# Top-k cross attention of a two-layer transformer block: one software pipeline over three units, and row maxima split in two parts

## Chip, cores and metric

One core of one Trainium2 chip. The metric is the device time of one execution in microseconds (us), the median of the runs.

## What is computed

Two transformer layers over 2048 tokens of 256 channels, 16 heads of 16. Layer 0: window attention, a top-k cross attention against 1601 context tokens, a gated MLP. Layer 1: full self attention, cross attention against the 1601 context tokens, an MLP. The change lies mostly in the top-k cross attention:

```
scores = jnp.einsum('bqhd,bkhd->bhqk', q, k) / jnp.sqrt(jnp.float32(D)).astype(h.dtype)
top_s, top_i = jax.lax.top_k(scores, TOPK)
attn = jax.nn.softmax(top_s, axis=-1)
v_bh = jnp.transpose(v, (0, 2, 1, 3))
vg = jnp.take_along_axis(v_bh[:, :, None, :, :], top_i[..., None], axis=3)
o = jnp.einsum('bhqk,bhqkd->bqhd', attn, vg).reshape(B, L, C)
```

with TOPK = 16.

## The kernel before

Work runs in stages, each a block of instruction streams written out by hand for the five engines, with semaphores between them. An attention goes head by head; a head's 2048 queries are four chunks of QC = 512, and a chunk of a head is a unit, 64 in all. A unit has four tiles of 128 queries. The loop over heads is unrolled by two, so eight units are one turn.

A unit of the top-k attention (`attention(topk=True)`, line 681) goes in two passes. **First pass, queries on partitions.** TensorE computes the scores of a tile against all 1601 keys in four matmuls into PSUM banks 0 to 3 (`stage_a`, line 779). ScalarE copies them to SBUF (`copy`, line 913), which frees the banks for the next tile. VectorE scans each of 20 parts of a row for its eight largest (line 1008), and merges the 160 candidates to the top 16: `max`, `match_replace` of these eight, `max` again (lines 1014, 1018, 1024). The 16th is the threshold. From it comes a mark for every score below: VectorE makes them for tiles 0 and 2 (line 1050), ScalarE for tiles 1 and 3 (line 927). The largest of each row is negated (line 1035) and split into three bfloat16 parts by four small steps (`split_step`, line 498), which TensorE transposes (line 802), ScalarE copies out (line 911) and three DMAs of SyncE put into rows of the query stack (line 748).

**Second pass, keys on partitions.** For each of 13 blocks of 128 keys TensorE computes the transposed scores less the maximum, and subtracts the marks with four more matmuls (`stage_b`, lines 810 and 814); ScalarE takes the exponential (`prob`, line 935), and TensorE multiplies with the values and a column of ones (`values`, line 828). Sums go out through ScalarE (line 941), are transposed (line 839), added up, inverted and divided on VectorE (lines 1082, 1090, 1095). Two PSUM banks, 4 and 5, take the blocks in turn, so a block waits for the exponential two before it.

`select` (line 994) takes the tiles in pairs: 40 scans, then the merges of both, then a mark. `note_counts` and `note_edges` (lines 1053, 1061) keep, for a check after the attention, how many candidates reach the threshold (one operation a tile) and the largest of the last candidates of the parts; a unit whose count is not 16 is done again by `redo_selection`.

The order around the change is that of `emit` on each engine (lines 852, 953, 1119). While a unit's second pass runs, the first pass of the next is under way (LEAD = 1). On ScalarE the copies of the unit ahead stand among the 13 exponentials: tile 2 before them, tile 3 behind the second, and tiles 0 and 1 of the unit after that at the end, behind a mark and the last exponentials.

The other attentions have no copies: VectorE reduces the scores in PSUM to row maxima (line 992), `split_max` splits them into three parts, and the second pass is as above without marks.

## Time and profile before

| | |
|---|---|
| median of 3 runs | 4113.73 us |
| lowest and highest run | 4102.67 and 4122.03 us |
| the profiled execution's own time | 4101.27 us |
| its span, first to last instruction | 4099.6 us |
| TensorE (matmul) busy | 3393.2 us, 83% |
| VectorE busy | 2953.1 us, 72% |
| ScalarE busy | 2412.4 us, 59% |
| mean granted clock of TensorE | 0.875 of 2.4 GHz |

In the rows PE is TensorE, PEld its weight load, DVE VectorE, ACT ScalarE, POOL GpSimd, SP SyncE (SPq its queue of DMA issues). L919 is line 919 of the kernel. A share of busy time is a mean over stages with different limits. Matmuls are pipelined and their ends modelled, so a busy PE is not a PE at its peak.

### The profile page before, as it was taken

What the parts mean: (1) busy time and instruction counts of PE and PEld (TensorE: products, weight loads), DVE (VectorE), ACT (ScalarE), POOL (GpSimd) and SP (SyncE); (2) the same over time, 40 slices, a digit from 0 to 9 for tenths busy, and PEclk for the clock granted to TensorE, in tenths of its full rate; (3) what the DMA queues carried; (4) which work ended last, traced back from release to release, by engine and by line L of the source; (5) the groups of instructions that cost most, each with busy time, mean ns of one, the idle gap of its engine ahead of it and who ended that gap; (6) DMA issues with size and microseconds to landing.
All of it is one profiled execution on the core that took longest, in us unless ns stands there. A gap on an engine that the chain in (4) does not pass through costs nothing. (4 is left out here: it accounts for less than half of the span.)

```text
span 4099.6 us, 69298 instructions
## 1 busy us (share of the span) xinstructions
PE 3393.2 (83%) x18661; PEld 1458.3 (36%) x18662; DVE 2953.1 (72%) x10569; ACT 2412.4 (59%) x3825; POOL 103.3 (3%) x179
## 2 busy tenths in 40 slices
PE   6667677777777788775977999999997799999989
PEld 5454233333333333333543222322224233333346
DVE  3436789888889888895226888888876688888841
ACT  1322577777767766773112777777773466666641
POOL 0001000000000000001000000000001000000011
PEclk8657688888889877887997999999998899999989
DMA  3422000000000000000014000000002100000000
GB/s 138 152 74 98 27 8 14 10 8 9 8 9 8 9 16 8 8 1 32 0 41 135 13 17 16 16 16 16 16 9 98 34 15 14 21 14 14 14 1 21
DMA packets 87127, 120.78 MB, mean 29 GB/s; under 512 B 15120, under 2 KB 72474, under 8 KB 86300
## 3 DMA queue, kind: packets, MB, share of 16 engines
q1 hardware_dynamic: 81659, 111.51, 8.7%
q10 hardware_dynamic: 5152, 5.71, 0.4%
q8 instruction: 120, 1.97, 0.2%
q14 instruction: 196, 1.60, 0.1%
HBM read 66.70 MB, written 49.68 MB: 28 GB/s over the span
## 5 line engine op out<-in xcount | busy, mean ns | idle before, releaser
L935 ACT ACTIVATE work<-ps 128x512 f32<-128x512 f32 (+1 forms) x2688 | 1524.2, 596 | 614.8 <-PE ps L814 297.2
L810 PE MATMUL ps<-q_stack,k_stack 100*128 100x512 bf16 (+1 forms) x2688 | 1027.0, 404 | 286.6 <-ACT work L935 254.2
L992 DVE TENSOR_REDUCE part_max<-ps 128x1 f32<-128x1024 f32 (+1 forms) x1024 | 1085.6, 1101 | 169.2 <-PE ps L794 160.2
L794 PE MATMUL ps<-k_stack,q_stack 97*128 97x512 bf16 (+1 forms) x3072 | 842.2, 381 | 144.6 <-ACT hT L919 65.5
L828 PE MATMUL ps<-work,v_head 128*32 128x512 f32 (+1 forms) x5376 | 864.3, 650 | 11.6 <-issue 11.6
L810 PEld LDWEIGHTS ps<-q_stack,k_stack 100*128 100x128 bf16 (+1 forms) x2688 | 241.8, 100 | 1146.9 <-ACT work L935 965.0
L1008 DVE MAX8 hT<-scratch 128x8 f32<-128x80 f32 (+1 forms) x2560 | 378.9, 227 | 164.8 <-ACT scratch L919 145.0
L794 PEld LDWEIGHTS ps<-k_stack,q_stack 97*128 97x128 bf16 x3072 | 275.8, 103 | 490.9 <-issue 105.6
L1008 DVE MAX8 hT<-hT 128x8 f32<-128x80 f32 (+1 forms) x2560 | 374.0, 226 | 25.2 <-ACT hT L919 25.2
L814 PE MATMUL ps<-neg_ident,scratch 128*128 128x128 bf16 (+1 forms) x3328 | 367.6, 239 | 0.0
L814 PEld LDWEIGHTS ps<-neg_ident,scratch 128*128 128x128 bf16 (+1 forms) x3328 | 293.5, 109 | 128.4 <-issue 51.1
L828 PEld LDWEIGHTS ps<-work,v_head 128*32 128x32 f32 (+1 forms) x5376 | 138.9, 112 | 307.4 <-issue 243.7
L919 ACT ACTIVATE scratch<-ps 128x1601 f32<-128x1601 f32 x128 | 192.1, 1501 | 56.2 <-PE ps L794 56.2
L941 ACT ACTIVATE o_acc<-ps 128x512 f32<-128x512 f32 x192 | 114.2, 595 | 158.1 <-PE ps L828 152.8
L919 ACT ACTIVATE hT<-ps 128x1601 f32<-128x1601 f32 x128 | 192.5, 1504 | 18.7 <-PE ps L794 18.5
L1082 DVE TENSOR_REDUCE o_sum<-ps 128x68 f32<-128x272 f32 x192 | 84.1, 438 | 144.9 <-PE ps L839 144.7
L1426 PE MATMUL ps<-hT,scratch 128*128 128x512 f32 x384 | 170.4, 604 | 2.2 <-PEq L345 2.2
L397 PE MATMUL ps<-ident,tok 128*128 128x128 f32 x192 | 47.2, 427 | 96.2 <-DVE tok L376 96.2
L1455 DVE TENSOR_TENSOR tok<-ps,row_bc 128x256 f32<-128x256 f32 x32 | 13.6, 424 | 150.3 <-PE ps L1433 150.3
L839 PE MATMUL ps<-ident,o_acc 128*128 128x128 f32 x768 | 119.7, 279 | 2.1 <-ACT o_acc L941 2.1
L1433 PE MATMUL ps<-scratch,work 128*128 128x256 f32 x512 | 112.6, 381 | 6.7 <-DVE work L1467 3.6
L927 ACT ACTIVATE scratch<-hT,thr_steep 128x1601 bf16<-128x1601 f32 x64 | 103.9, 1623 | 6.9 <-issue 6.9
(161 smaller groups left out, 2740.1 us busy)
## 6 DMA issues: line engine op xcount, KB each, us to landing
q_stack<-q_rows SPq DMA_DIRECT2D x64, 384.0 KB, 3.6
q_rows<-work SPq DMA_DIRECT2D x32, 384.0 KB, 2.5
k_stack<-k_rows SPq DMA_DIRECT2D x32, 384.0 KB, 4.4
k_rows<-work SPq DMA_DIRECT2D x28, 384.0 KB, 2.5
k_stack<-k_rows SPq DMA_DIRECT2D x32, 300.2 KB, 4.0
q_stack<-max_T SPq DMA_DIRECT2D x576, 1.0 KB
q_rows<-work SPq DMA_DIRECT2D x32, 256.0 KB, 2.9
k_rows<-work SPq DMA_DIRECT2D x28, 256.0 KB, 2.9
```

What stands on the lines that cost most here:

```text
L794: last = nc.tensor.matmul(ps[:, bank + (k0 - lo) // 512, 0:w], q_stack[0:A_ROWS, e, q:q + P], k_stack[0:A_ROWS, e, k0:k0 + w], start=True, ...
L810: last = nc.tensor.matmul(out, k_stack[0:B_ROWS, e, u * P:u * P + w], q_stack[0:B_ROWS, e, c * QC:(c + 1) * QC], start=True, stop=True)
L814: last = nc.tensor.matmul(out[:, i * P:(i + 1) * P], marks[:, (c % 2) * QT + i, u * P:u * P + w], neg_ident[:, :], start=False, stop=True, ...
L828: nc.tensor.matmul(ps[GROW * j:GROW * (j + 1), 6, :], v_head[0:w, e, u, :], probs[0:w, slot_of(e, c, u), :], start=(u < 4), stop=(u + 4 >= ...
L839: last = nc.tensor.transpose(ps[:, 7, i * P:(i + 1) * P], o_acc[:, c % 2, i * P:(i + 1) * P], ident[:, :])
L919: act.activation(row_scores[i][:, 0:nk], ps[:, 0:4, :].rearrange("p b n -> p (b n)")[:, 0:nk], ACT.Copy).then_inc(copied, 1)
L935: act.activation(probs[0:w, slot_of(e, c, u), :], ps[0:w, bank_of(e, c, u), :], ACT.Exp).then_inc(p_ok, 1)
L941: act.activation(o_acc[:, c % 2, :], ps[:, 6, :], ACT.Copy).then_inc(acc_out, 1)
L992: nc.vector.reduce_max(part_max[:, c % 2, a:a + 1], s, axis=AX.X).then_inc(a_read, 1)
L1008: last = nc.vector.max(cand[:, i, j * PART_TOP:(j + 1) * PART_TOP], row_scores[i][:, bound[j]:bound[j + 1]])
L1426: last = nc.tensor.matmul(ps[:, 2 * (n % 2) + s, :], w1[:, k, s * HID + b * P:s * HID + (b + 1) * P], hT[:, k, c * QC:(c + 1) * QC], start ...
L1433: last = nc.tensor.matmul(ps[:, 4 + t % 4, 0:C], hidden[:, b, (t % QT) * P:(t % QT + 1) * P], w_down[:, b, :], start=(b == 0), stop=(b == ...
```

## The change

The top-k attention becomes a function of its own, `topk_attention`, and `attention` loses its branches for it. Its streams are written as periods over three units: `cur` (first pass), `p1` (the unit before, whose marks and maxima are finished and whose blocks 0 to 7 run) and `p2` (two before, blocks 8 to 12), with `nxt` for the tiles copied ahead. Two drain periods follow the last unit. The candidates get a buffer for two units, and the merges of a tile are issued between the scans of the next. The four counts of a unit become one operation over four tiles, whose sum is to be 64. GpSimd does the division, with two halves of the buffers in turn. SyncE loads the next head's stacks, and GpSimd copies its values, one unit later (c == 1). The maxima are split into two parts everywhere (window, top-k, self and cross attention), so two rows go through transpose, copy and DMA instead of three, and the stack of the second pass has 99 rows instead of 100. The row of the mask for the last attention is written to memory at setup and loaded from there. The check after the attention adds up a few operations differently.

```diff
--- before.py
+++ after.py
...
-B_ROWS = STACK + 4
+B_ROWS = STACK + 3
...
-        neg_max = sb("neg_max", [P, 2, NT])
+        neg_max = sb("neg_max", [P, NT])
+        cand = sb("cand", [P, 2, QT, CANDS])
         max_parts = sb("max_parts", [P, P], BF16)
...
         def split_step(dve, n, i, step, base, done):


-            top, rest = neg_max[:, 0, 0:n], neg_max[:, 1, 0:n]
-            part = [max_parts[:, i * n:(i + 1) * n] for i in range(3)]
+            top = neg_max[:, 0:n]
+            part = [max_parts[:, i * n:(i + 1) * n] for i in range(2)]
             dve.wait_ge(step, base + 1 + i)
             if i == 0:
                 nc.vector.tensor_copy(part[0], top).then_inc(step, 1)
-            elif i == 1:
-                nc.vector.tensor_tensor(rest, top, part[0], ALU.subtract).then_inc(step, 1)
-            elif i == 2:
-                nc.vector.tensor_copy(part[1], rest).then_inc(step, 1)
             else:
-                nc.vector.tensor_tensor(part[2], rest, part[1], ALU.subtract).then_inc(done, 1)
+                nc.vector.tensor_tensor(part[1], top, part[0], ALU.subtract).then_inc(done, 1)

         def split_max(dve, n, step, base, done):
-            for i in range(4):
+            for i in range(2):
                 split_step(dve, n, i, step, base, done)

...
+                        for part in range(2):
+                            sp.dma_start(q_stack[MAX_ROW + part:MAX_ROW + part + 1, e, c * QC:(c + 1) * QC]
+                                         .rearrange("o (t q) -> o t q", q=P),
+                                         max_T[part * QT:(part + 1) * QT, :]).then_inc(mrow_in, 16)
+
+                    load_stack(sp, 0, 0, nk, loaded)
+
...
+                            max_rows(p1)
+                        if cur and cur[2] == 1 and not (isinstance(cur[0], int) and cur[0] + 1 >= H):
+                            h, e, c = cur
+                            wait(sp, st_ok, NQC * KB * h)
+                            load_stack(sp, h + 1, 1 - e, nk, loaded)
+                    steps(sp, period)
+
...
+                    def divide(at):
+                        h, e, c = at
+                        here = slice((c % 2) * QT, (c % 2 + 1) * QT)
+                        pool.wait_ge(inverse, number(at) + 1)
+                        nc.gpsimd.tensor_tensor(tok[:, c * QT:(c + 1) * QT, bass.ds(h * D, D)], o_sum[:, here, 0:D],
+                                                o_rec[:, here, :].to_broadcast([P, QT, D]), ALU.mult).then_inc(o_step, 1)
+
+                    def period(cur, p1, p2, nxt):
+                        if cur and cur[2] == 1 and not (isinstance(cur[0], int) and cur[0] + 1 >= H):
+                            copy_v(cur[0] + 1, 1 - cur[1])
+                        if p2:
+                            divide(p2)
+                    steps(pool, period)
+
...
+                        g = number(at)
+                        w = width[u]
+                        if u == 0:
+                            pe.wait_ge(marks_d, QT // 2 * (g + 1))
+                            pe.wait_ge(marks_a, QT // 2 * (g + 1))
+                            pe.wait_ge(mrow_in, 32 * (g + 1))
+                        wait(pe, p_ok, KB * g + u - 1)
+                        out = ps[0:w, bank_of(at, u), :]
+                        nc.tensor.matmul(out, k_stack[0:B_ROWS, e, u * P:u * P + w], q_stack[0:B_ROWS, e, c * QC:(c + 1) * QC],
+                                         start=True, stop=True)
+                        for i in range(QT):
+                            last = nc.tensor.matmul(out[:, i * P:(i + 1) * P], marks[:, (c % 2) * QT + i, u * P:u * P + w],
+                                                    neg_ident[:, :], start=False, stop=True, skip_group_check=True)
+                        last.then_inc(st_ok, 1)
+
...
+                    def period(cur, p1, p2, nxt):
+                        if p2:
+                            stage_b(p2, 8)
+                            stage_b(p2, 9)
+                            values(p2, (4, 5, 6, 7))
+                        if cur:
+                            stage_a(cur, 2)
+                        if p1:
+                            transpose_max(p1)
+                        if p2:
+                            stage_b(p2, 10)
+                            stage_b(p2, 11)
+                            stage_b(p2, 12)
+                        if cur:
+                            stage_a(cur, 3)
+                        if p1:
+                            stage_b(p1, 0)
+                            stage_b(p1, 1)
+                        if p2:
+                            values(p2, (8, 9, 10, 11, 12))
+                        if p1:
+                            stage_b(p1, 2)
+                        if nxt:
+                            stage_a(nxt, 0)
+                        if p1:
+                            stage_b(p1, 3)
+                            stage_b(p1, 4)
+                        if p2:
+                            transpose_out(p2)
+                        if p1:
+                            stage_b(p1, 5)
+                            stage_b(p1, 6)
+                        if nxt:
+                            stage_a(nxt, 1)
+                        if p1:
+                            values(p1, (0, 1, 2, 3))
+                            stage_b(p1, 7)
+                    steps(pe, period)
+
...
+                    def copy(at, i):
+
+                        g = number(at)
+                        act.wait_ge(a_ready, QT * g + i + 1)
+
+                        wait(act, marks_a if i % 2 else marks_d, QT // 2 * (g - 1) + i // 2 + 1)
+                        act.activation(row_scores[i][:, 0:nk], ps[:, 0:4, :].rearrange("p b n -> p (b n)")[:, 0:nk], ACT.Copy
+                                       ).then_inc(copied, 1)
+
...
+                    def period(cur, p1, p2, nxt):
+                        if cur:
+                            copy(cur, 1)
+                        if p2:
+                            prob(p2, 8)
+                            prob(p2, 9)
+                        if p1:
+                            mark(p1, 3)
+                            max_out(p1)
+                        if p2:
+                            prob(p2, 10)
+                        if cur:
+                            copy(cur, 2)
+                        if p2:
+                            prob(p2, 11)
+                            prob(p2, 12)
+                        if p1:
+                            prob(p1, 0)
+                            prob(p1, 1)
+                        if cur:
+                            copy(cur, 3)
+                        if p2:
+                            sums_out(p2)
+                        if p1:
+                            prob(p1, 2)
+                        if cur:
+                            mark(cur, 1)
+                        if p1:
+                            prob(p1, 3)
+                            prob(p1, 4)
+                        if nxt:
+                            copy(nxt, 0)
+                        if p1:
+                            prob(p1, 5)
+                            prob(p1, 6)
+                            prob(p1, 7)
+                    steps(act, period)
+
+                @block.vector
...
+                    def scan(at, i, j0, j1):
+
+                        h, e, c = at
+                        g = number(at)
+                        if j0 == 0:
+                            dve.wait_ge(copied, QT * g + i + 1)
+                            if i == 0:
+                                wait(dve, kept, g - 1)
+                            dve.sem_inc(passed, 1)
+                        for j in range(j0, j1):
+                            last = nc.vector.max(cand[:, c % 2, i, j * PART_TOP:(j + 1) * PART_TOP],
+                                                 row_scores[i][:, bound[j]:bound[j + 1]])
+                        if j1 == PARTS:
+                            last.then_inc(scanned, 1)
+
...
+                    def note(at):
+
+                        h, e, c = at
+                        g = number(at)
+                        here = bass.ds(g * QT, QT)
+                        dve.wait_ge(t_step, 3 * QT * (g + 1))
+                        wait(dve, kept, g - 1)
+                        nc.vector.scalar_tensor_tensor(
+                            reached, cand[:, c % 2, :, :], 0.0, tops[:, c % 2, :, TOPK - 1:TOPK].to_broadcast([P, QT, CANDS]),
+                            ALU.add, ALU.is_ge, accum_out=count_now[:, c % 2:c % 2 + 1]).then_inc(counted, 1)
+                        nc.vector.tensor_reduce(edges[:, here], cand[:, c % 2, :, PART_TOP - 1::PART_TOP], axis=AX.X, op=ALU.max)
+                        nc.vector.tensor_copy(thrs[:, here], tops[:, c % 2, :, TOPK - 1])
+                        dve.wait_ge(counted, g + 1)
+                        nc.vector.tensor_copy(counts[:, bass.ds(g, 1)], count_now[:, c % 2:c % 2 + 1]).then_inc(kept, 1)
+
...
+                    def period(cur, p1, p2, nxt):
+                        if cur:
+                            scan(cur, 0, 0, 3)
+                        if p1:
+                            top(p1, 3)
+                        if cur:
+                            scan(cur, 0, 3, 5)
+                        if p1:
+                            negate(p1)
+                            rest(p1, 3)
+                        if cur:
+                            scan(cur, 0, 5, 7)
+                        if p1:
+                            split(p1, 0)
+                            next_top(p1, 3)
+                            split(p1, 1)
+                        if cur:
+                            scan(cur, 0, 7, 10)
+                        if p1:
+                            steep(p1, 3)
+                        if cur:
+                            scan(cur, 0, 10, PARTS)
+                        if p1:
+                            note(p1)
+                        for i in range(1, QT):
+                            if cur:
+                                scan(cur, i, 0, 3)
+                                top(cur, i - 1)
+                                scan(cur, i, 3, 6)
+                                rest(cur, i - 1)
+                                scan(cur, i, 6, 9)
+                                next_top(cur, i - 1)
+                                scan(cur, i, 9, 12)
+                                if i == 2:
+                                    steep(cur, 1)
+                            if i == 3 and p2:
+                                add_groups(p2)
+                            if cur:
+                                scan(cur, i, 12, 15)
+                            if i == 3 and p2:
+                                invert(p2)
+                            if cur:
+                                scan(cur, i, 15, PARTS)
+                                if i % 2:
+                                    mark(cur, i - 1)
+                    steps(dve, period)
```

## Rows read from the trace of the kernel before

**Rows 1.** Windows of stages: length; busy PE, PEld, DVE, ACT, POOL; clock, DMA.
```profile
425.20:1865.80 1440.60, 1112.23 (x7065) 486.38 (x7063) 1251.92 (x7546) 1052.61 (x1329) 5.97 (x14) 0.82 0.03 9
...
2285.00:3030.00 745.00, 726.10 (x3940) 220.95 (x3941) 624.59 (x913) 558.91 (x1028) 5.95 (x14) 0.99 0.05 16
3210.00:3940.00 730.00, 705.36 (x3825) 225.62 (x3824) 567.45 (x1005) 497.31 (x962) 5.95 (x14) 0.99 0.05 15
```
**Rows 2.** Groups of instructions by line, the top-k stage: busy, mean | idle before, releasers.
```profile
L1008 DVE MAX8 hT<-scratch 128x8 f32<-128x80 f32 (+1 forms) x2560 | 378.9, 227 | 164.8 <-ACT scratch L919 145.0 <-issue 18.9
```
**Rows 3.** Line 1035: duration min/median/max in ns, first and last start.
```profile
L1035 DVE TENSOR_SCALAR neg_max<-tops x64: 169/169/172, 440.1 to 1860.8; 128x4 f32<-128x4 f32 x64
```
**Rows 4.** Timeline of VectorE over one unit: start us, us, instructions, idle before.
```profile
828.68 2.96 DVE L1008 MAX8 hT<-scratch 128x8 f32<-128x80 f32 x20 [1.70 <-ACT scratch L919]
831.56 0.56 DVE L1014 MAX8 tops<-hT 128x8 f32<-128x160 f32 x2
...
834.28 5.81 DVE L1008 MAX8 hT<-hT 128x8 f32<-128x80 f32 x40
840.01 0.55 DVE L1014 MAX8 tops<-hT 128x8 f32<-128x160 f32 x2
...
843.27 0.43 DVE L1082 TENSOR_REDUCE o_sum<-ps 128x68 f32<-128x272 f32 x1
843.62 0.37 DVE L1057 TENSOR_SCALAR_CACHE_REDUCE w_qkv<-hT,tops 128x160 f32<-128x160 f32 x1
...
844.81 0.17 DVE L1090 RECIPROCAL o_rec<-o_sum 128x4 f32<-128x4 f32 x1
...
845.15 0.22 DVE L1095 TENSOR_TENSOR tok<-o_sum,o_rec 128x64 f32 x1
845.58 2.96 DVE L1008 MAX8 hT<-scratch 128x8 f32<-128x80 f32 x20 [0.20 <-issue]
848.83 2.96 DVE L1008 MAX8 hT<-scratch 128x8 f32<-128x80 f32 x20 [0.29 <-ACT scratch L919]
```
**Rows 5.** Windows of 22.5 us in the top-k stage, columns as in rows 1.
```profile
829.00:851.50 22.50, 16.15 (x122) 7.36 (x121) 21.89 (x136) 18.82 (x24) 0.00 (x0) 1.00 0.01 2
...
806.50:829.00 22.50, 18.69 (x108) 8.28 (x106) 15.71 (x94) 15.12 (x21) 0.00 (x0) 0.67 0.01 2
```
**Rows 6.** Timeline of all engines, 1215 to 1240 us.
```profile
1216.82 1.51 PE L794 MATMUL ps<-k_stack,q_stack 97*128 97x512 bf16 x4
...
1221.26 0.62 PE L810 MATMUL ps<-q_stack,k_stack 100*128 100x512 bf16 x1
...
1222.10 0.63 PE L810 MATMUL ps<-q_stack,k_stack 100*128 100x512 bf16 x1
...
1226.34 0.39 PE L810 MATMUL ps<-q_stack,k_stack 100*128 100x512 bf16 x1 [0.28 <-ACT work L935]
...
1226.88 1.06 PE L828 MATMUL ps<-work,v_head 128*32 128x512 f32 x8
1227.07 0.60 ACT L935 ACTIVATE work<-ps 128x512 f32<-128x512 f32 x1 [0.30 <-PE ps L814]
...
1235.31 0.85 PE L794 MATMUL ps<-k_stack,q_stack 97*128 97x512 bf16 x4
...
1236.20 1.51 ACT L919 ACTIVATE scratch<-ps 128x1601 f32<-128x1601 f32 x1 [0.19 <-PE ps L794]
```
**Rows 7.** Timeline of all engines at the end of the top-k stage.
```profile
1865.68 1.19 SPq L748 DMA_DIRECT2D q_stack<-max_T  x2
...
1868.13 0.38 PE L810 MATMUL ps<-q_stack,k_stack 100*128 100x512 bf16 x1 [1.97 <-DMA q_stack<-max_T]
```
**Rows 8.** Groups of instructions by line, the whole span.
```profile
L464 DVE TENSOR_TENSOR work<-work 128x512 f32<-128x512 f32 x64 | 42.4, 663 | 87.3 <-ACT work L453 87.3
...
L1391 DVE TENSOR_TENSOR tok<-tok,gates 128x256 f32<-128x256 f32 x48 | 31.6, 659 | 1.7
...
L1458 DVE TENSOR_TENSOR tok<-tok,gates 128x256 f32<-128x256 f32 x32 | 13.6, 424 | 1.1
```

More of the change, by code:

```diff
@@ L170, in build @@
         reached = w_qkv[:, 0, 0:QT * CANDS].rearrange("p (i n) -> p i n", i=QT)
-        counts, edges, thrs = (w_qkv[:, 1, i * NQT:(i + 1) * NQT] for i in range(3))
+        edges, thrs = (w_qkv[:, 1, i * NQT:(i + 1) * NQT] for i in range(2))
+        counts = w_qkv[:, 1, 2 * NQT:2 * NQT + UNITS]
+        count_now = w_qkv[:, 1, 2 * NQT + UNITS:2 * NQT + UNITS + 2]
         bad = w_qkv[:, 0, 0:NQT]
@@ L185, in build @@
         stored = sem("stored")
+        passed = sem("passed")
         max_T_ps = ps[:, 7, 0:P // 2].bitcast(BF16)
@@ L545, in max_rows @@
                         sp.wait_ge(mT_out, h + 1)
-                        for part in range(3):
+                        for part in range(2):
                             sp.dma_start(q_stack[MAX_ROW + part:MAX_ROW + part + 1, e, :].rearrange("o (t q) -> o t q", q=P),
@@ L678, in _, with attention @@
                     finish(H - 1)
-        def attention(pfx, nk, topk=False, mask=False):
+        def attention(pfx, nk, mask=False):
             KB = -(-nk // P)
@@ L746, in max_rows @@
                         sp.wait_ge(mT_out, NQC * h + c + 1)
-                        for part in range(3):
+                        for part in range(2):
                             sp.dma_start(q_stack[MAX_ROW + part:MAX_ROW + part + 1, e, c * QC:(c + 1) * QC]
@@ L809, in stage_b @@
                         out = ps[0:w, bank_of(e, c, u), :]
[L810 to L816 removed]
+                        nc.tensor.matmul(out, k_stack[0:B_ROWS, e, u * P:u * P + w], q_stack[0:B_ROWS, e, c * QC:(c + 1) * QC],
+                                         start=True, stop=True).then_inc(st_ok, 1)
                     def values(h, e, c, grp):
@@ L846, in _ @@
                             transpose_max(0, 0, g)
-                    if topk:
-                        transpose_max(0, 0, 0)
-                        for a in range(2):
-                            stage_a(0, 0, 1, a)
                     def emit(h, e, c, first, a_on, a_on2):
@@ L956, in emit @@
                         mx = (h + n, (e + n) % 2, (c + LEAD - 1) % NQC) if a_on or c + LEAD - 1 < NQC else None
-                        if topk:
-                            mark(h, e, c, QT - 1)
-                            if not first:
-                                sums_out(*prev)
-                            if a_on:
-                                copy(*ahead(h, e, c), 2)
                         for gi, grp in enumerate(groups):
@@ L1221, in unit @@
                         sp.wait_ge(mT_out, m + 1)
-                        for part in range(3):
+                        for part in range(2):
                             sp.dma_start(q_stack[MAX_ROW + part:MAX_ROW + part + 1, 0, 0:QC].rearrange("o (t q) -> o t q", q=P),
@@ L1538, in build @@
                 all_of(w_kv, C), "vc0")
-        attention("top", CTX, topk=True)
+        topk_attention("top")
         check_selection()
```

425 lines of the change are left out of this document (229 added, 196 removed).

## The prediction

> **What bounds the kernel now.** I read the trace by stage first. The first layer's top-k attention runs from the first scan at 425 us to the drain behind 1868 [rows 1, 7], and holds a third of the span; nearly all edits lie in it. The reader should see there that no engine is full: of 1440.6 us VectorE is busy 1251.9, TensorE 1112.2, ScalarE 1052.6, and TensorE's mean granted clock is 0.82, while in the two attentions of the second layer TensorE is busy over 96% at 0.99 [rows 1]. So these two are bound by TensorE, the top-k stage by waits. Next I asked what VectorE waits for: 145.0 us stand before the scans of tiles in scratch, released by ScalarE's copy of the scores (line 919), 2.3 us for each of the 64 units [rows 2]. The negation of the maxima comes once a unit, 64 times from 440.1 to 1860.8, so a unit lasts (1860.8 - 440.1)/63 = 22.55 us [rows 3]. Then one unit in which VectorE hardly stopped, from its scan at 828.68 to the next one's at 848.83: 20.15 us with 0.20 and 0.29 idle at its end, so 19.66 us of work [rows 4]. The stage loses 2.9 us a unit to scores that come late, because ScalarE copies the next unit's first two tiles as the last things of a unit. Of two stretches of 22.5 us side by side, the one with the clock at 1.00 has VectorE busy 21.9, the one at 0.67 only 15.7 [rows 5]: a slow TensorE makes the copies later still.
>
> **The change, part by part: VectorE.** The 80 scans stay (40 take 840.01 - 834.28 = 5.73 us), so 11.5 us stay [rows 4]. (1) Two of four split steps go. Pair one's merges and mark last 834.28 - 831.56 = 2.72 us, pair two's 843.27 - 840.01 = 3.26; the 0.54 between them is the negation and four splits, 0.11 each, so two are 0.2. (2) Four counts, 843.62 to 844.81 = 1.19 us, become one operation over 640 elements with two tensors read. Lines 1458 and 464 take 424 ns for 256 and 663 for 512 [rows 8], 0.93 ns an element, so 640 take 0.78, and reading back and copying the sum some 0.15: 0.25 less. Ends: nothing saved (four short ones cost no more per element), or 0.6 (the rate of the best row). I take 0.25, as line 464 is the nearest in shape. (3) The division leaves for GpSimd: 845.15 to 845.58, of which 0.20 is the gap, so 0.2; ends 0 and 0.43. (4) Merges between scans: each keeps its own issue; what waits for its forerunner now has scans in between. I take 0, ends 0 and 0.3. Sum 19.66 - 0.65 = 19.0 us, ends 18.3 and 19.6.
>
> **The copies.** They are ordered a tile ahead: copy(nxt,0) stands before the last three exponentials, copy(cur,1) opens the period. Whether they are in time depends on the loop of ScalarE and TensorE, so I walk one period at full clock. Issue steps: an exponential 0.5 and a copy 1.4 (0.60 and 1.51 recorded; back to back they overlap by 0.1), a mark 1.5, an estimate from the copy of the same shape; scores to copy 1236.20 - 1235.31 = 0.89, transposed block to exponential 1227.07 - 1226.34 = 0.73, block to the next matmul 0.54, four values 1.06 [rows 6]. The two maximum rows: last issue at 1865.68 + 1.19, TensorE released 1868.13, so 2 issues and 1.26 us [rows 7]. From mark(cur,1) at 0: exponentials 3 and 4 and copy(nxt,0) end at 4.0; exponentials 5 and 6 at 4.9; the scores of (nxt,1) at 4.2 to 5.1, values to 6.1, block 7, so exponential 7 at 6.8 (1.9 idle); copy(nxt,1) to 8.8, exponentials 8 and 9, mark(p1,3), the maxima out at 11.5; rows landed at 14.0; meanwhile exponential 10, copy 2, 11 and 12 to 14.3; scores of tile 3 to 14.5, block 0 of the next unit behind them, exponential 0 at 15.2 (0.9 idle), 1, copy 3 to 17.6, sums, exponential 2, and the next mark at 18.6. On this walk the copies land some 2 us before their scans, and VectorE's 19.0 sets the period; the cover is thin, 0.4 us a unit and a buffer of 2 us.
>
> What waits anew: block 0 of a unit waits for all four marks and the rows, with values 8 to 12 and the scores of (nxt,0) queued behind it on TensorE, and copy(cur,3) behind its exponential on ScalarE. transpose_max waits for VectorE's split 2 us into the period, blocks 10 to 12 and tile 3 behind it. The walk has both in time. SyncE's load of the next head moves one unit later, still two units before its first use; two instead of three row transfers shorten its queue: 0. GpSimd's copy of a head's values moves with it, ahead of the division in GpSimd's queue, and both have a unit's time: 0.
>
> **Clock.** At half clock four score matmuls take 1.51 us against 0.85, a block 1222.10 - 1221.26 = 0.84 against 0.54 [rows 6]. TensorE's work in a unit is then 4 x 1.51 + 13 x 0.84 + 13 x 0.53 + 1.4 = 25.2 us, at full clock 4 x 0.85 + 13 x 0.54 + 13 x 0.27 + 0.8 = 14.7. With a share f of the time low, a unit takes about 19.0 + 6.2 f. The fast stretch has f = 0, the stage's mean of 0.82 is f = 0.36 [rows 1, 5]. The new order has no gap of TensorE over 1.4 us in my walk, and I take f = 0.12: 19.7 us.
>
> **GpSimd's division.** Where line 1391 multiplies two tensors while GpSimd adds, it takes 659 ns, where line 1458 does the same shape mostly alone, 424 [rows 8]. So VectorE can be held 0.24 us, and only if one of its two-tensor operations or marks meets the division; behind invert come five scans (0.7 us), which read one tensor. I take 0, ends 0 and 0.24 us a unit (15 us). The Trainium skill (SBUF — State Buffer, Who interferes with whom) says that the port pair shared by VectorE and GpSimd is an exclusive lock, held for the whole instruction, and that operations with a single SBUF input outside the 2-port modes don't contend; by that rule the rows of line 1391 are the blocked case and the scans are not.
>
> **Elsewhere.** In the two attentions of the second layer two splits leave VectorE, not the bound: 0; at most TensorE's idle time there, 18.9 + 24.6 = 44 us [rows 1]. Window attention's maxima, a mask row written to memory at setup, its load from there, and a few operations of the final check: each within 2 us and beside other work, 0. The drain after the last unit has five blocks of the unit before it in front of its own pass: about +3 us.
>
> **Sum.** (22.55 - 19.7) x 64 = 182 us; 4101.3 (the profiled execution, span 4099.6) - 182 + 3 = 3922. The profiled execution lies 12.4 us below the median of the runs, so I add half of it: 3928.
>
> **The rivals.**
> A, a clean pipeline: the clock stays up and weaving pays, 18.3 to 19.1 us a unit: 3922 - 90 to - 38, about 3840 to 3890. For it: TensorE would work 14.7 of 19 us without long gaps. Against: 0.4 us of slack in the loop. 0.20.
> B, the clock goes on as before, f near 0.36: 21.2 us, 3922 + 96 = 4018, and up to no change. For it: the stage's mean of 0.82. 0.17, of which 0.04 within 0.5%. The Trainium skill (TensorE: Matmul & The Clock Gate, A second HAM failure mode: psum-queue depth-cycling) says that matmul groups that cycle through PSUM banks with small idles between them make the clock go down and up; by that rule small slots speak against this change, and this trace's 0.82 beside 0.99 agrees.
> C, slower: TensorE becomes the bound, as slots of one to two blocks, each waiting for an exponential, hold the clock low. It decides from f = 0.57, where 19.0 + 6.2 f reaches 22.55; at f = 1 it costs 2.65 x 64 = 170 us more than before, about 4275. For it: the stretch at 0.67 kept VectorE to 15.7 of 22.5 us [rows 5]. Against: the walk leaves TensorE no gap over 1.4 us, and it does 14.7 us of work in 19. 0.07, a seventh of it within 0.5%.
> D, the change doesn't do what it says: the one count over four tiles doesn't sum as the four did, units are flagged, and the second pass redoes them. Sixteen whole-row operations of 1601 elements at a scan's rate (2.87 us per 1601) are 46 us a unit, with the pass some 60: up to +3,800 us. 0.02.
> E, the division meets VectorE every unit: 3943 with the rest as forecast. 0.02.
>
> **How the numbers follow.** Forecast 0.52 (units of 19.1 to 20.5 us, 3890 to 3980), A 0.20, B 0.17, C 0.07, D 0.02, E 0.02. The range 3845 to 4035 holds the forecast, E, nearly all of A and two thirds of B. What a measurement of this kernel can tell from no change is about 0.5%, 20 us, as the runs shown lie that far apart. Faster: 0.52 + 0.20 + 0.13 + 0.02 = 0.87; within 0.5%: 0.04 + 0.01 = 0.05; slower: 0.06 + 0.02 = 0.08.
>
> **What would show it.** Right: the negation every 19 to 20.5 us; the wait of the scans for line 919's successor gone from 145 us to under 40; VectorE busy over 93% in the stage, the clock at 0.9 or more; the two later attentions unchanged. Wrong steps would show as scans that still wait for copies (the loop is longer than the walk: look at whether exponential 0 waits for the rows, or exponential 7 for values), as a count operation far from 0.8 us, or as a clock at or below 0.82. A unit over 22 us refutes the forecast.

## The result and the profile after

The changed kernel takes 3978.82 us (median of four, 3970.18 to 3986.80) against 4115.48 of the kernel before beside it: ratio 0.9671, 95% interval 0.9640 to 0.9702. Measured again in a later session it took 3900.87 us (3898.04 to 3903.91) against 4110.17: ratio 0.9481, 0.9444 to 0.9518. The forecast of 3928 lies between the two, and the range holds both. Of the 78 us between them 64 are one event, to which the text comes below; the rest is a unit that is 0.13 us shorter (8 us in 64) and the spread of the runs.

First the windows of stages of the first measurement, columns as in [rows 1]: the units of the top-k stage, its drain, the check with what follows up to the output projection, and the two later attentions.

```profile
425.20:1665.80 1240.60, 1001.82 (x7016) 450.69 (x7017) 1174.41 (x7011) 1008.28 (x1321) 24.10 (x76) 0.90 0.04 10
1665.80:1689.80 24.00, 19.18 (x148) 8.32 (x145) 3.45 (x16) 13.25 (x23) 0.53 (x2) 0.93 0.00 1
1689.80:1785.00 95.20, 32.36 (x129) 11.62 (x129) 34.54 (x43) 15.93 (x21) 0.96 (x4) 0.61 0.02 7
2154.00:2899.00 745.00, 726.88 (x3933) 221.22 (x3932) 608.15 (x799) 557.36 (x1026) 5.95 (x14) 0.98 0.06 16
3079.00:3809.00 730.00, 705.59 (x3824) 226.28 (x3824) 547.56 (x880) 496.28 (x961) 5.96 (x14) 0.99 0.05 15
```

In the top-k stage VectorE is now busy 94.7% (1174.41 of 1240.60), and the clock is 0.90 instead of 0.82; the two later attentions stand as in [rows 1]. Then the negation, which comes once a unit:

```profile
L1294 DVE TENSOR_SCALAR neg_max<-tops x64: 139/151/171, 440.0 to 1665.8; 128x4 f32<-128x4 f32 x64
```

A unit takes (1665.8 - 440.0)/63 = 19.46 us, where [rows 3] gave 22.55 and the forecast 19.7. The groups by line show where the waits went (busy, mean | idle before, releasers):

```profile
L1208 ACT ACTIVATE work<-ps 128x512 f32<-128x512 f32 (+1 forms) x832 | 465.3, 600 | 195.9 <-PE ps L1106 195.1
L1268 DVE MAX8 cand<-hT 128x8 f32<-128x80 f32 (+1 forms) x2560 | 421.3, 227 | 22.6 <-ACT hT L1192 22.6
L1268 DVE MAX8 cand<-scratch 128x8 f32<-128x80 f32 (+1 forms) x2560 | 416.8, 228 | 45.8 <-ACT scratch L1192 35.3 <-issue 7.2
L1320 DVE SCALAR_TENSOR_TENSOR w_qkv<-cand,tops 128x640 f32<-128x640 f32 x64 | 51.7, 807 | 0.0
L1060 POOL TENSOR_TENSOR tok<-o_sum,o_rec 128x64 f32 (+1 forms) x64 | 18.7, 293 | 1043.5 <-DVE o_rec L1342 1043.5
L1563 DVE MAX8 tops<-ps 128x8 f32<-128x1601 f32 x4 | 7.3, 1826 | 20.9 <-PE ps L1492 20.9
```

The copies hold the scans of tiles in scratch for 35.3 us, where [rows 2] had 145.0; the scans of tiles in hT wait 22.6 us, hardly less than the 25.2 before. The row of L1563 must not be there at all if no unit is flagged: it is the second pass, which runs its first maxima over four tiles once, so for one unit. From the end of the drain to the output projection's first transpose it took 1782.84 - 1689.80 = 93.04 us. The row that ends this stretch, and from the second measurement the attention's last inversion, which starts 0.5 us before the end of the drain, and the row that ends the same stretch there (in brackets: idle time and what ended it):

```profile
1782.84 3.39 PE L1607 MATMUL ps<-ident,tok 128*128 128x128 f32 x16 [9.90 <-PEq L1464]
```
```profile
1679.65 0.18 DVE L1342 RECIPROCAL o_rec<-o_sum 128x4 f32<-128x4 f32 x1
...
1709.20 3.65 PE L1607 MATMUL ps<-ident,tok 128*128 128x128 f32 x16 [23.81 <-PEq L1464]
```

That is 1709.20 - 1680.15 = 29.05 us, with nothing on the second pass's lines. The redone unit so costs 93.04 - 29.05 = 64.0 us, and the second measurement is the one that shows the change alone: its units take 19.33 us, its profiled execution 3898.04.

VectorE in one of the changed kernel's fast units (timeline: start, us, instructions), cut to the places that the forecast had priced:

```profile
1066.45 0.15 DVE L1294 TENSOR_SCALAR neg_max<-tops 128x4 f32<-128x4 f32 x1
1066.51 0.08 DVE L1282 MATCH_VALUE_LOAD w_o<-tops,cand 128x8 f32 x1
...
1067.10 0.15 DVE L511 CAST max_parts<-neg_max 128x4 bf16<-128x4 f32 x1
1067.16 0.32 DVE L1288 MAX8 tops<-w_o 128x8 f32<-128x160 f32 x1
1067.39 0.14 DVE L513 TENSOR_TENSOR max_parts<-neg_max,max_parts 128x4 bf16<-128x4 f32 x1
1067.46 0.52 DVE L1268 MAX8 cand<-scratch 128x8 f32<-128x80 f32 x3
...
1069.39 0.80 DVE L1320 SCALAR_TENSOR_TENSOR w_qkv<-cand,tops 128x640 f32<-128x640 f32 x1
1070.12 0.08 DVE L1320 DVE_READ_ACCUMULATOR w_qkv<-cand,tops 128x1 f32 x1
...
1070.39 0.15 DVE L1326 COPY w_qkv<-w_qkv 128x1 f32 x1
1070.57 0.53 DVE L1268 MAX8 cand<-scratch 128x8 f32<-128x80 f32 x3
...
1075.59 0.31 DVE L1277 MAX8 tops<-cand 128x8 f32<-128x160 f32 x1
1075.81 0.51 DVE L1268 MAX8 cand<-hT 128x8 f32<-128x80 f32 x3
1076.24 0.07 DVE L1282 MATCH_VALUE_LOAD w_o<-tops,cand 128x8 f32 x1
1076.30 0.31 DVE L1282 MATCH_REPLACE8 w_o<-tops,cand 128x160 f32<-128x160 f32 x1
1076.53 0.52 DVE L1268 MAX8 cand<-hT 128x8 f32<-128x80 f32 x3
1076.96 0.31 DVE L1288 MAX8 tops<-w_o 128x8 f32<-128x160 f32 x1
1077.19 0.51 DVE L1268 MAX8 cand<-hT 128x8 f32<-128x80 f32 x3
...
1084.74 0.15 DVE L1294 TENSOR_SCALAR neg_max<-tops 128x4 f32<-128x4 f32 x1
```

The next negation comes 18.29 us after the first, with no wait between; [rows 4] had 19.66 us of work. A tile's three merges cost 0.22 + 0.29 + 0.23 = 0.74 us from start to start, with three scans between each two.

### The profile page after: what moved, and what is told of

Read it like the earlier page. It is cut to its first block and busy times, and to the rows that moved or that the text cites. A ratio compares the mean times of both kernels' runs of the same rounds, so it can differ in the third digit from the quotient of the medians.

```text
span 3968.7 us, 68667 instructions
## 1 busy us (share of the span) xinstructions
PE 3316.3 (84%) x18773; PEld 1431.3 (36%) x18774; DVE 2865.7 (72%) x9799; ACT 2387.0 (60%) x3844; POOL 122.5 (3%) x244
## 5 line engine op out<-in xcount | busy, mean ns | idle before, releaser
L804 PE MATMUL ps<-q_stack,k_stack 99*128 99x512 bf16 (+1 forms) x1856 | 663.3, 389 | 45.7 <-ACT work L887 30.9
L788 PE MATMUL ps<-k_stack,q_stack 97*128 97x512 bf16 (+1 forms) x2048 | 561.5, 367 | 50.2 <-DMA k_stack<-k_rows 42.9
L1208 ACT ACTIVATE work<-ps 128x512 f32<-128x512 f32 (+1 forms) x832 | 465.3, 600 | 195.9 <-PE ps L1106 195.1
L817 PE MATMUL ps<-work,v_head 128*32 128x512 f32 (+1 forms) x3712 | 537.8, 610 | 0.0
L1103 PE MATMUL ps<-q_stack,k_stack 99*128 99x512 bf16 (+1 forms) x832 | 348.4, 419 | 127.9 <-ACT work L1208 119.3
L1268 DVE MAX8 cand<-scratch 128x8 f32<-128x80 f32 (+1 forms) x2560 | 416.8, 228 | 45.8 <-ACT scratch L1192 35.3
L1268 DVE MAX8 cand<-hT 128x8 f32<-128x80 f32 (+1 forms) x2560 | 421.3, 227 | 22.6 <-ACT hT L1192 22.6
L804 PEld LDWEIGHTS ps<-q_stack,k_stack 99*128 99x128 bf16 (+1 forms) x1856 | 154.6, 97 | 698.9 <-ACT work L887 599.0
L1082 PE MATMUL ps<-k_stack,q_stack 97*128 97x512 bf16 (+1 forms) x1024 | 234.4, 355 | 138.5 <-ACT scratch L1192 62.3
L1106 PE MATMUL ps<-neg_ident,scratch 128*128 128x128 bf16 (+1 forms) x3328 | 348.5, 230 | 0.0
L1106 PEld LDWEIGHTS ps<-neg_ident,scratch 128*128 128x128 bf16 (+1 forms) x3328 | 280.0, 105 | 115.8 <-issue 31.2
L1122 PE MATMUL ps<-work,v_head 128*32 128x512 f32 (+1 forms) x1664 | 307.7, 722 | 0.0
L1103 PEld LDWEIGHTS ps<-q_stack,k_stack 99*128 99x128 bf16 (+1 forms) x832 | 85.3, 102 | 319.2 <-ACT work L1208 196.9
L893 ACT ACTIVATE o_acc<-ps 128x512 f32<-128x512 f32 x128 | 76.4, 597 | 136.2 <-PE ps L817 136.2
L817 PEld LDWEIGHTS ps<-work,v_head 128*32 128x32 f32 (+1 forms) x3712 | 85.8, 108 | 191.6 <-issue 145.8
```

The lines of the kernel that those rows point to most:

```text
L788: last = nc.tensor.matmul(ps[:, bank + (k0 - lo) // 512, 0:w], q_stack[0:A_ROWS, e, q:q + P], k_stack[0:A_ROWS, e, k0:k0 + w], start=True, ...
L804: nc.tensor.matmul(out, k_stack[0:B_ROWS, e, u * P:u * P + w], q_stack[0:B_ROWS, e, c * QC:(c + 1) * QC], start=True, stop=True).then_inc( ...
L817: nc.tensor.matmul(ps[GROW * j:GROW * (j + 1), 6, :], v_head[0:w, e, u, :], probs[0:w, slot_of(e, c, u), :], start=(u < 4), stop=(u + 4 >= ...
L1082: last = nc.tensor.matmul(ps[:, k0 // 512, 0:w], q_stack[0:A_ROWS, e, q:q + P], k_stack[0:A_ROWS, e, k0:k0 + w], start=True, stop=True)
L1103: nc.tensor.matmul(out, k_stack[0:B_ROWS, e, u * P:u * P + w], q_stack[0:B_ROWS, e, c * QC:(c + 1) * QC], start=True, stop=True)
L1106: last = nc.tensor.matmul(out[:, i * P:(i + 1) * P], marks[:, (c % 2) * QT + i, u * P:u * P + w], neg_ident[:, :], start=False, stop=True, ...
```

## The experiments

The kernels ran in three groups, and a last one by itself. The expectations of the first two groups were worked from 3979 us, before it was known that the redone unit in it would not come back; readings below go against 3901. All kernels but the fourth are edits of the changed kernel.

**Why was a unit redone?** Two parts of the maxima ahead of the top-k stage could change its input in the last bits (theory R), or the one count over four tiles could be wrong (theory S). The check has two more tests, of the parts' eighth candidates and of the threshold's range; the third kernel keeps these and leaves the count out.

Window attention with three parts:
```
- split_max(dve, NT, step, 2 * h, parts_ok)
+ split_three(dve, NT, step, 4 * h, parts_ok)
...
```


> The changed kernel, with the window attention's maxima in three parts again (three rows, 100 rows in its transposed pass); the other attentions stay at two. Theory R (rounding): two parts in the window attention, which runs ahead of the top-k attention, change the last bits of its input, two scores tie at a sixteenth place, and one unit is flagged rightly and redone. Then no unit is redone here: the time from the last unit to the first transpose of the output projection is 29 us as before the change, not 93, and the run takes about 3979 - 64 = 3915 us. Theory S (sum): the single count over four tiles sometimes counts wrongly. Then one unit or more is still redone: about 3979 us. The window attention itself should cost the same within 2 us.

Four counts:
```
+ for i in range(QT):
+     last = nc.vector.tensor_scalar(reached[:, i, :], cand[:, c % 2, i, :], tops[:, c % 2, i, TOPK - 1:TOPK],
+                 None, ALU.is_ge, ALU.add, accum_out=counts[:, bass.ds(g * QT + i, 1)])
...
```


> The changed kernel with the four counts per unit of the kernel before (one per tile, each against 16), in place of the one count against 64. Theory S: nothing is redone, about 3979 - 64 + 13 = 3928 us at most (four counts take 1.19 us where the one with its read-back and copy takes about 1.0). Theory R: the same unit is redone, 3979 to 3992 us, with 93 us between the last unit and the output projection.

The count left out of the final check:
```
- nc.vector.tensor_tensor(unit_bad, unit_bad, unit_bad2, ALU.add).then_inc(bad_ok, 1)
+ nc.vector.tensor_copy(unit_bad, unit_bad).then_inc(bad_ok, 1)
```


> The changed kernel whose final check leaves the counts out (it still makes them, and still tests edges and thresholds). This prices the second pass: if the count is what flags the unit (both theories), nothing is redone, and the run takes 3979 - 64 = 3915 us. If the unit is flagged by the test of the parts' eighth candidates or by the threshold's range, it is redone here too: 3979 us.

The kernel before, with two parts in its window attention:
```
- split_max(dve, NT, step, 4 * h, parts_ok)
+ split_two(dve, NT, step, 2 * h, parts_ok)
...
```


> The kernel before with one edit of the change alone: the window attention's maxima in two parts (two rows, 99 rows in its transposed pass there). Theory R: one unit is redone here too, 4115 + 64 = 4179 us, slower than before by 1.5%. Theory S: nothing is redone, 4115 us within 0.5%.

Measured: 3903.38, 3918.51, 3906.36 and 4108.78 us (the last at a ratio of 0.9981, 0.9949 to 1.0012). None of the four redid a unit. If the changed kernel always redoes one, that contradicts R twice (the four counts see the changed kernel's own data, and two parts in the kernel before flag nothing) and S once (three parts keep the one count). Next came a flag for too high a count alone, and the four counts in the form of the one:
```
- nc.vector.tensor_scalar(unit_bad2, counts, float(QT * TOPK), None, ALU.not_equal)
+ nc.vector.tensor_scalar(unit_bad2, counts, float(QT * TOPK), None, ALU.is_gt)
```


> The changed kernel, which flags a unit only where its count is above 64 (before: unequal to 64). If the count that flags a unit is too high (a candidate just under the sixteenth is taken for one that reaches it, or a tie), one unit is redone here too: 93 us between the last unit and the output projection, about 3979 us. If it is too low (candidates lost from the sum), or if the unit is flagged on one chip alone, nothing is redone: 29 us there, about 3910 us.


```
+ last = nc.vector.scalar_tensor_tensor(reached[:, i, :], cand[:, c % 2, i, :], 0.0,
+     tops[:, c % 2, i, TOPK - 1:TOPK].to_broadcast([P, CANDS]), ALU.add, ALU.is_ge,
+     accum_out=counts[:, bass.ds(g * QT + i, 1)])
...
```


> The changed kernel with four counts per unit, each of one tile and against 16, but in the form of the changed kernel's count (two tensors read, the sixteenth place broadcast). If the form of the comparison is what counts wrongly, one unit is redone: about 3985 us. If it is the sum over four tiles in one operation, nothing is redone: about 3920 us.

Measured: 3908.59 and 3901.83 us, again without a second pass. So the changed kernel itself was run once more, with no edit.

> The changed kernel once more, unchanged, on another chip. If its one count falls short of 64 for one unit whenever it runs (the count above 64 is excluded by now, and every kernel with another count or another order ran without the second pass), one unit is redone again: 93 us between the last unit and the output projection, about 3979 us. If the redone unit belonged to the chip or the moment of the first measurement, nothing is redone: 29 us there, and about 3908 us, as in the run that flags only counts above 64.

Measured: 3900.87 us, all four executions within 3 us of it and none with the time of a redone unit, while all four of the first measurement have that time (3970 us and more; the profile shows the second pass in one of them). The redone unit belongs to the first measurement, not to the change as such. So the six kernels above tell nothing between R and S: without an edit nothing is redone either. What flagged the unit stays open. The program, and with it the rounding, the form of the count and its sum, is the same in both measurements, so neither theory alone explains it; which of the three tests flagged it, and whether the chip (another one the second time) had a part in it, no run shows.

**What does each part of the re-timing bring?** First the copies a tile ahead are undone, and the weaving:
```
  def period(cur, p1, p2, nxt):            # TensorE
+     if cur:
+         stage_a(cur, 0)
+         stage_a(cur, 1)
...
-         stage_a(nxt, 0)
...
-         stage_a(nxt, 1)
  def period(cur, p1, p2, nxt):            # ScalarE
      if cur:
+         copy(cur, 0)
          copy(cur, 1)
...
-         copy(nxt, 0)
```


> The changed kernel in which the scores and copies of a unit's first two tiles stand at the start of their own period, as the last work before their scans, in place of a tile ahead. Theory T (the copies set the time, as the prediction has it): the scans of these tiles wait again, about 2 us a unit, the unit takes 21 to 22.5 us instead of 19.46, and the run 3979 + 64 x 2 = 4107 us (4080 to 4170). Rival U (the gain is VectorE's shorter work and the woven merges, and the copies were hidden anyway): at most 0.5 us a unit, under 4011 us.


```
+ top(cur, i - 1)
+ rest(cur, i - 1)
+ next_top(cur, i - 1)
...
+ scan(cur, i, 0, 12)
...
- scan(cur, i, 0, 3)
- top(cur, i - 1)
- scan(cur, i, 3, 6)
- rest(cur, i - 1)
- scan(cur, i, 6, 9)
- next_top(cur, i - 1)
- scan(cur, i, 9, 12)
...
```
The merges of a unit's last tile go into one piece likewise, and with them the negation and the splits.

> The changed kernel with each tile's merges in one piece behind its scan, no scans between them. The prediction gave weaving nothing (at most 0.3 us a unit): 3979 us, up to 3998. Rival V (weaving hides what each merge waits for its forerunner, and this is why the fast units take 18.2 us and not 19.0): the fast units take about 18.9 us, the run 3979 + 64 x 0.6 = 4017 us.

Measured without the copies ahead: 3950.51 us, 50 above the 3901, 0.95 us a unit (20.28 against 19.33). The groups by line of that kernel:

```profile
L1261 DVE MAX8 cand<-hT 128x8 f32<-128x80 f32 (+1 forms) x2560 | 418.2, 226 | 0.0
L1261 DVE MAX8 cand<-scratch 128x8 f32<-128x80 f32 (+1 forms) x2560 | 416.9, 228 | 135.1 <-ACT scratch L1188 133.1
```

Theory T had the wait right, (133.1 - 12.4)/63 = 1.9 us a unit (12.4 stand before the first scan of all), but not the price: the changed kernel's VectorE waits too, and here the scans of the tiles in hT no longer do (21.0 us in the second measurement). VectorE's waits inside the units rise from 57 to 121 us, 1.0 a unit, which is the price. The clock was 0.92. With the whole change but this, 160 of some 210 us remain. Neither theory's figure holds; the copies ahead are worth a quarter.

Without weaving: 4006.95 us, 106 more, well above both expectations (at most 19, and 38). A unit takes 21.07 us, the commonest 20.6 to 21.0. One tile's merges there, timeline of VectorE:

```profile
1012.42 0.33 DVE L1277 MAX8 tops<-cand 128x8 f32<-128x160 f32 x1
1013.02 0.09 DVE L1282 MATCH_VALUE_LOAD w_o<-tops,cand 128x8 f32 x1 [0.27 <-DVE tops L1277]
1013.10 0.31 DVE L1282 MATCH_REPLACE8 w_o<-tops,cand 128x160 f32<-128x160 f32 x1
1013.55 0.33 DVE L1288 MAX8 tops<-w_o 128x8 f32<-128x160 f32 x1
1013.80 0.23 DVE L1268 MAX8 cand<-scratch 128x8 f32<-128x80 f32 x1
```

They take 1013.80 - 1012.42 = 1.38 us against 0.74 woven: each waits for its forerunner's result. This chain is one of the longer ones, the next takes 1.25. In a unit of 20.86 us the merges take 4.78 us against 2.97 in a woven one, the negation, the splits and the threshold steps 0.95 against 0.28, together 2.5 us more; the mean unit is 1.7 us longer, as hardly a scan waits for its copy here. The 106 us are not what weaving brings against the kernel before: that kernel had the chains of two tiles side by side and spent 3.33 us a unit on the merges, worked out below, so most of the wait was hidden there already, and weaving is worth about 0.4 us a unit, 24 us in all.

**What makes the slow units slow?** Of the changed kernel's 63 intervals 24 were under 18.5 us, with a mean granted clock of 0.96, and 21 were 20 us or longer, with 0.84. One slow unit (21.93 us from 1021.74) in three views. TensorE:

```profile
1018.77 0.39 PE L1103 MATMUL ps<-q_stack,k_stack 99*128 99x512 bf16 x1 [0.76 <-ACT work L1208]
...
1020.65 0.98 PE L1082 MATMUL ps<-k_stack,q_stack 97*128 97x512 bf16 x4 [0.78 <-ACT scratch L1192]
1021.56 1.93 PE L1122 MATMUL ps<-work,v_head 128*32 128x512 f32 x8
1023.42 0.61 PE L1103 MATMUL ps<-q_stack,k_stack 99*128 99x512 bf16 x1
```

Windows, columns as in [rows 1]:

```profile
1019.00:1021.00 2.00, 1.22 (x12) 0.75 (x11) 1.88 (x8) 2.00 (x4) 0.29 (x1) 1.00 0.00 0
1021.00:1023.00 2.00, 2.00 (x12) 0.30 (x9) 2.00 (x16) 0.57 (x2) 0.00 (x0) 0.56 0.03 8
```

ScalarE, then VectorE:

```profile
1024.49 0.60 ACT L1208 ACTIVATE work<-ps 128x512 f32<-128x512 f32 x1 [2.92 <-PE ps L1106]
1024.98 1.50 ACT L1192 ACTIVATE scratch<-ps 128x1601 f32<-128x1601 f32 x1
```
```profile
1026.64 0.53 DVE L1268 MAX8 cand<-scratch 128x8 f32<-128x80 f32 x3 [0.81 <-ACT scratch L1192]
...
1036.07 0.53 DVE L1268 MAX8 cand<-hT 128x8 f32<-128x80 f32 x3 [1.05 <-ACT hT L1192]
```

Read in order: TensorE waits 0.76 and 0.78 us for an exponential and a copy, its clock falls from 1.00 to 0.56 of a slice, so to 1.2 GHz for most of it, the values of chunks 0 to 3 take 1.93 us instead of the 1.06 of [rows 6], block 7 stands behind them, exponential 7 waits 2.92 us for it, the copy behind that exponential is late, and VectorE stops for 0.81 us. This is the first of the unit's three longer stops. The pattern comes again (TensorE waits 0.94 and 0.76 us, its clock falls to 0.62 and 0.53 of two slices) and ends in the 1.05 us of the last row. The third, 1.30 us at 1042.71, belongs to the turn of the loop: five units, eight apart, still take 19.65 to 19.92 us in the kernel with spare matmuls below. Two edits cut this chain at different links. One fills TensorE's waits, the other takes the values out from between:
```
...
+ pe.wait_ge(mT_out, number(p1) + 1)
+ fill(cur, 7, 64, 3)
  stage_a(cur, 3)
...
+ fill(cur, 6, 0, 2)
  stage_b(p1, 5)
  stage_b(p1, 6)
+ fill(cur, 6, 0, 2)
  stage_a(nxt, 1)
```


> The changed kernel with seven spare matmuls a unit on TensorE (three of 448 columns ahead of the scores of tile 3, two of 512 ahead of block 5 and two ahead of the scores of the next unit's second tile; results unused), at the two places where its trace shows TensorE waiting 0.76 to 0.94 us for a copy or an exponential, each ahead of a slice with the clock at 0.5. Theory K (the low clock follows these gaps, and the slow units follow the clock): the stage's mean clock rises from 0.90 to 0.95 or more, the mean unit falls from 19.46 towards 18.7 us, and the run is some 40 us below the changed kernel's. Rival L (the clock does not depend on these gaps, and the added 1.4 us of TensorE's work delays copies): the clock stays at 0.90 or below, the unit is 19.5 to 20.2 us, and the run 0 to 50 us above.


```
- values(p1, (0, 1, 2, 3))
  stage_b(p1, 7)
+ values(p1, (0, 1, 2, 3))
```


> The changed kernel with the values of chunks 0 to 3 behind block 7 on TensorE instead of ahead of it. The walk of the prediction has its first idle place there: exponential 7, and with it the copy of the next unit's second tile, waits for values (1.9 us at full clock; 2.8 us in the changed kernel's slow units). If that wait holds the slow units, they get shorter by some 0.7 us and the run is about 20 us below the changed kernel's. If it is covered, or moves behind the values, the run is the same within 10 us.

Measured: 3837.21 us with the spare matmuls (ratio 0.9327, 0.9290 to 0.9363) and 3839.60 with the values behind (0.9326, 0.9289 to 0.9363); the changed kernel, on the same chip, 3900.87. The windows of the units, first with the spare matmuls, then with the values behind:

```profile
425.20:1597.37 1172.17, 998.57 (x7463) 452.22 (x7467) 1163.46 (x7004) 1002.22 (x1324) 24.22 (x76) 0.98 0.04 11
```
```profile
425.20:1601.00 1175.80, 956.73 (x7018) 439.99 (x7019) 1164.20 (x7007) 1011.13 (x1322) 24.10 (x76) 0.92 0.04 11
```

Both have VectorE busy 99% and nearly all units at 18.3 us (means 18.39 and 18.44). The first raises the clock from 0.91 (the second measurement's stage) to 0.98; the second leaves it at 0.92 and gains as much. In that kernel the exponentials' line is:

```profile
L1208 ACT ACTIVATE work<-ps 128x512 f32<-128x512 f32 (+1 forms) x832 | 463.9, 601 | 111.0 <-PE ps L1106 110.4
```

110.4 us of waiting for blocks instead of 195.1 (191.9 in the second measurement), and the scans wait for copies no more. So at 0.92 the low clock costs next to nothing by itself (18.44 us a unit against 18.39 at 0.98); it cost through one place in TensorE's order where a half-speed matmul stood ahead of what ScalarE waited for. Theory K is right in what drives the clock here and that the slow units follow it, but the clock need not be mended. Theory L's delay didn't come: the spare matmuls take time in which TensorE waited. Which of their three places counts, no run shows.

Last, both edits together, and the count written straight to its place:
```
- accum_out=count_now[:, c % 2:c % 2 + 1]
+ accum_out=counts[:, bass.ds(g, 1)]
...
- dve.wait_ge(counted, g + 1)
- nc.vector.tensor_copy(counts[:, bass.ds(g, 1)], count_now[:, c % 2:c % 2 + 1]).then_inc(kept, 1)
```


> The changed kernel with both last edits together (the spare matmuls, and the values of chunks 0 to 3 behind block 7), and the count written straight into its place, without the copy and the wait for it (0.18 us a unit of VectorE's time). If the two edits removed the same loss, and VectorE is the bound now, the spare matmuls add nothing: the commonest unit is 18.3 - 0.2 = 18.1 us, the mean unit within 0.15 of it, and the run 3837 - 13 = 3824 us. If they removed different losses, the run would be another 40 to 60 us lower, under 3790; that would need units below VectorE's work. If VectorE is not the bound, the copy's removal gives nothing: 3837 us.

Measured: 3828.78 us (ratio 0.9316, 0.9286 to 0.9346), commonest unit 18.11 to 18.12, mean 18.25. The two edits removed the same loss, and VectorE's work is the bound now: 0.18 us less of it took 0.18 us from the commonest unit and 0.14 from the mean. The run is 8 us below the one with the spare matmuls, where 13 were expected. This version beats both kernels, by 72 us the changed one.

## Why the prediction was right, and where it wasn't

**The forecast as a whole.** A unit of 19.7 us was forecast and one of 19.46 measured, 19.33 the second time. It came out so close because two steps missed in opposite directions, which is luck. For the profiled execution the sum gave 3922, and it took 3970.18: the redone unit, for which the sum has no term, adds 64.0, the units take off (19.7 - 19.46) x 64 = 15.4, the shorter drain 1.6, together 3969.

**VectorE, 19.0 us: mis-sized.** The commonest unit without a wait takes 18.3, the lower end that was given. Four more rows of the unit of [rows 4], threshold steps and marks:

```profile
833.20 0.15 DVE L1048 TENSOR_SCALAR thr_steep<-tops 128x1 f32<-128x1 f32 x1
833.31 1.06 DVE L1050 TENSOR_SCALAR scratch<-scratch,tops 128x1601 bf16<-128x1601 f32 x1
...
842.24 0.15 DVE L1048 TENSOR_SCALAR thr_steep<-tops 128x1 f32<-128x1 f32 x1
842.31 1.05 DVE L1050 TENSOR_SCALAR scratch<-hT,tops 128x1601 bf16<-128x1601 f32 x1
```

Weaving was taken at 0. There the merges of two pairs without marks, threshold steps, negation and splits are 2.72 - 0.97 - 0.11 and 3.26 - 0.96 - 0.07 - 0.54, 3.33 us together, now 4 x 0.74, so 0.37 saved. Negation and splits took 0.54; now the starts around them show 0.06 + 0.06 + 0.07, so 0.35 saved where 0.2 was taken, as here too a chain was waited for. The division saved 0.23, as taken; the gap of 0.20 behind it is not in the 19.66. The count was right in size: 1.19 us before, 0.73 + 0.18 now, so 0.28 against 0.25, and the kernel with four counts agrees, with a commonest unit of 18.55 against 18.30. But it is not one operation in place of four that saves it: four counts in the form of the one take 0.97 us and need no copy, and that kernel's commonest unit is 18.35. The four terms make 1.23 of the 19.66 - 18.29 = 1.37; the threshold steps, 0.05 each now, and small differences make the rest. The negation, the splits and the division were not undone one by one; their share is read from the rows.

**The walk.** Its first idle place, exponential 7 behind the values, is the one that made the slow units; its 1.9 us at full clock grew to 2.9 at half. The cover of 0.4 us a unit was called thin, and there it gave way. The second place, exponential 0 behind the rows, never showed: blocks waited for the rows 1.8 us in all 64 units.

**The clock, f = 0.12: too low.** The clock of 0.90 is f = 0.20 (a share f at half speed makes a mean of 1 - f/2). The sum's form 19.0 + 6.2 f gives 19.5 from 18.3 and 0.20, but this agreement is luck: with the values behind, f = 0.16 and a unit takes 18.44, not 19.3. By the prediction's own figures TensorE's work, 14.7 + 10.5 f, passes the 19.0 only from f = 0.41, so at 0.12 there was no such share to pay. The term is a delay at one place, not a share of TensorE's work. The Trainium skill (TensorE: Matmul & The Clock Gate, A second HAM failure mode: psum-queue depth-cycling) lays such falls of the clock to small idles between matmul groups; the kernel with the spare matmuls agrees (0.98 with the idles filled), and the kernel with the values behind shows that its time need not follow.

**Terms at nothing.** The later attentions stand at the same length and the same busy time of TensorE; VectorE's fell by 16 and 20 us there, which brought nothing, as forecast. Window attention's edit alone changed nothing measurable (0.9981). The drain is 24.0 us against 1883.40 - 1860.80 = 22.6, +1.4 where +3 was taken. Beside GpSimd's division, 293 ns, only scans ran in all 64 units, and these took 225 ns in the mean, the others 228, so rival E did not occur; the exclusive lock that the Trainium skill describes (SBUF — State Buffer, Who interferes with whom) would not touch scans with one input, and the trace agrees for these.

**Rivals.** A (18.3 to 19.1 us a unit) is where one moved line brings the kernel, not where the change left it. B and C priced the clock by its share and did not come. D was given 0.02 for a wrong count that flags many units. In the first measurement one unit was redone, at 64.0 us where about 60 was worked out. Its reason, the sum over four tiles, no run shows, and the cause is not known.

## What to carry over

Before a copy or an exponential is moved earlier, look at what stands ahead of its producer in that engine's order: one line moved on TensorE was worth 61 us, more than the copies a tile ahead. Weave dependent small operations into independent ones: a chain of three in one piece cost 1.25 to 1.38 us, two chains side by side 0.83 each, woven 0.74. And where a kernel has a second pass that depends on data, look first at whether it ran, before two times are compared.

## What was not expected of the hardware

Seven spare matmuls a unit, put where TensorE waits, raised the granted clock of the stage from 0.91 to 0.98 and shortened the run by 64 us, although TensorE did more work. And one unit was flagged, by their times, in all four executions of one measurement and in none of the same kernel's four in another; no run here explains it.
